# Layer 1 experts and shared expert of a two-layer gated cross-attention and MoE network in one block instead of two

**Profiler page.** One profiled execution on the slowest core, in us unless ns is written; L12 is line 12 of the kernel. 1 busy time (PEld: TensorE's weight loads), 2 busy tenths in 40 slices (PEclk: granted clock), 3 DMA queues, 4 the chain that ended last, 5 costly groups with the idle time before them and its releaser, 6 DMA issues. The chain is left out here.

```text
span 1582.0 us, 35780 instructions
## 1 busy us (share of the span) xinstructions
PE 1410.8 (89%) x9141; PEld 1172.2 (74%) x9142; DVE 827.1 (52%) x2386; ACT 750.9 (47%) x2268; POOL 473.2 (30%) x735
## 2 busy tenths in 40 slices
PE   6998688489999999993799999999649999995998
PEld 5675466389999999992566666666449999994887
DVE  3676588534443344431688888888532232321344
ACT  2222133244444444441798988989514434342232
POOL 1100378601111111113234544543321221213454
PEclk9999699689999999996999999999769999997999
DMA  3228211221111111113545546544132222222443
GB/s 94 66 64 283 72 67 71 103 70 46 46 50 50 46 46 46 46 43 107 193 149 194 183 150 199 177 149 166 51 130 70 73 69 70 71 68 70 128 139 115
DMA packets 106788, 159.41 MB, mean 101 GB/s; under 512 B 14410, under 2 KB 70964, under 8 KB 106484
## 3 DMA queue, kind: packets, MB, share of 16 engines
q1 hardware_dynamic: 81548, 99.15, 19.2%
q0 software_dynamic: 19104, 52.19, 10.1%
q10 hardware_dynamic: 6088, 7.52, 1.4%
HBM read 79.38 MB, written 45.88 MB: 79 GB/s over the span
## 5 line engine op out<-in xcount | busy, mean ns | idle before, releaser
L1115 PE MATMUL e_up_ps<-sb_e_xt,sb_v_spec 128*128 128x128 f32 x3408 | 407.3, 276 | 0.0
L1115 PEld LDWEIGHTS e_up_ps<-sb_e_xt,sb_v_spec 128*128 128x128 f32 x3408 | 395.6, 193 | 0.1
L1018 POOL DMA_DIRECT2D expert_rows<-sb_e_out x142 | 109.1, 768 | 586.6 <-DVE sb_e_out L1082 584.3
L1126 PE MATMUL e_out_ps<-sb_ffn,sb_e_h 128*128 x1136 | 268.9, 380 | 1.7 <-DVE sb_e_out L1082 1.7
L1126 PEld LDWEIGHTS e_out_ps<-sb_ffn,sb_e_h 128*128 128x128 f32 x1136 | 205.0, 190 | 24.4 <-issue 2.5
L1329 ACT ACTIVATE sb_v_spec<-d_s_ps,sb_d_neg_max 128x256 f32<-128x256 f32 x384 | 181.9, 513 | 2.0 <-DVE sb_d_neg_max L1441 1.9
L1441 DVE TENSOR_REDUCE sb_d_neg_max<-d_s_ps 128x2 f32<-128x512 f32 x256 | 167.4, 682 | 27.8 <-PE d_s_ps L1517 25.0
L1034 ACT COPY sb_e_xt<-e_xt_ps 128x256 f32<-128x256 f32 x142 | 52.8, 372 | 228.7 <-PE e_xt_ps L1101 228.7
L1082 DVE TENSOR_TENSOR sb_e_out<-e_out_ps,sb_down_bias 128x256 f32<-128x256 f32 x142 | 60.2, 424 | 193.3 <-PE e_out_ps L1126 193.3
L1071 DVE SCALAR_TENSOR_TENSOR sb_e_h<-e_up_ps,sb_e_up_cols,sb_e_act_out 128x128 f32<-128x128 f32 x284 | 80.0, 345 | 144.4 <-PE e_up_ps L1115 144.4
L996 DVE COPY sb_v_spec<-sb_ffn 128x1024 f32 x142 | 98.5, 694 | 91.2 <-issue 87.4
(11 more groups left out here) (244 smaller groups left out, 2089.5 us busy)
## 6 DMA issues: line engine op xcount, KB each, us to landing
sb_e_xg<-routed_rows SPq DMA_DIRECT2D x142, 128.0 KB, 2.0
expert_rows<-sb_e_out POOLq DMA_DIRECT2D x142, 128.0 KB, 2.1
sb_d_k_stack<-sb_ffn SPq DMA_DIRECT2D x64, 256.0 KB
sb_d_q_stack<-sb_ffn SPq DMA_DIRECT2D x64, 256.0 KB
sb_ffn<-L_ffn_W SPq DMA_DIRECT2D x24, 512.0 KB, 10.3
sb_ffn<-L_ffn_ew SPq DMA_DIRECT2D x16, 512.0 KB, 5.6
sb_ctx_in<-ctx SPq DMA_DIRECT2D x16, 256.0 KB, 2.8
sb_x<-x SPq DMA_DIRECT2D x16, 256.0 KB, 3.0
```

The source lines that it names most:

```text
L1018: pool.dma_start(g.expert_out[layer][ds((s - 2) * P, P), :], out[p][:])\
L1115: k = nc.tensor.matmul(up_ps[u][q][:, f * P:(f + 1) * P], up_w[q][:, at:at + P], xt[q][:, c, :], start=c == 0, stop=c == KD - 1)
L1126: k = nc.tensor.matmul(out_ps[:, 0:D], h[p][:, f, :], w[:, ds(e, 1), at:at + D], start=f == 0, stop=f == KF - 1)
```

**Starting point.**

| | us |
|---|---|
| median of 3 executions | 1585.78 (1581.06 to 1586.83) |
| profiled execution, its own time | 1583.68 |
| its span in the profile | 1582.0 |
| TensorE busy over the span | 1410.8 (89%) |
| VectorE, ScalarE, GpSimd busy | 827.1, 750.9, 473.2 |
| from 1434 us to the end: span, TensorE busy | 148.00, 126.30 |
| from 1441 to 1456 us: span, TensorE busy, granted clock | 15.00, 1.38, 0.56 |
| from 1467 to 1508 us: span, TensorE busy, granted clock | 41.00, 41.00, 1.00 |

**Computes.**

```python
x = x + tanh(g_ffn[0]) * L0_ffn(layernorm(x), ...)
x = x + tanh(g_xattn[1]) * L1_xattn(layernorm(x), ctx, ctx, ...)
x = x + tanh(g_ffn[1]) * L1_ffn(layernorm(x), ...)

def L1_ffn(x, ...):                       # 8 experts, top 2, hidden width 512
    flat = x.reshape(-1, 256)
    probs = softmax(flat @ router_w + router_b)
    top_w, top_i = top_k(probs, 2)
    top_w = top_w / sum(top_w)
    comb = zeros_like(probs).at[arange(T)[:, None], top_i].set(top_w)
    shared = gelu(flat @ sw1 + sb1) @ sw2 + sb2
    h = gelu(einsum('td,edh->eth', flat, ew1) + eb1)
    eo = einsum('eth,ehd->etd', h, ew2) + eb2
    return shared + einsum('te,etd->td', comb, eo)
```

**Change tried.** The shared expert becomes a class, `Shared`, whose methods are called inside the block of `experts(..., 1)`. Each engine goes from its expert work to its shared work with no barrier. The shared weights are loaded by GpSimd's queue at the block's head and no longer by SyncE's; the shared biases are loaded and turned there too, ahead of the first expert tile. TensorE turns the rows of shared batch 0 during the last expert steps. The shared output banks are the banks that held the experts' first products, and the row, hidden and gather buffers lie in room that the experts' weight copies leave free. On GpSimd a drain after the copy of the indices is replaced by a semaphore and a small addition. GpSimd still waits for all expert stores before its first gather.

```diff
@@ experts, layer 1 @@
         @block.sync
-            if layer:
-                for half in range(2):
-                    load_expert1(sp, io, g, 2 * E, half)
             skewed(sp, 2, body, tiles)
+            if layer:
+                sh.sync(sp)
         @block.gpsimd
+            if layer:
+                sh.gpsimd_weights(pool)
             skewed(pool, 2, body, tiles)
             for p in range(2):
                 pool.wait_ge(stored[p], 16 * ((tiles + 1 - p) // 2))
+            if layer:
+                sh.gpsimd(nc, pool)
         @block.scalar
             load_biases(act, io, g, layer)
+            if layer:
+                sh.scalar_biases(act)
             act.preload_act_table(ACT.Gelu if layer else ACT.Silu)
...
             skewed(act, 2, body, tiles)
+            if layer:
+                sh.scalar(nc, act)
         @block.vector
             nc.vector.tensor_copy(up_cols[:], xt_ps[:, 0:ups * E * KF]).then_inc(bias_ready, 1)
+            if layer:
+                sh.vector_bias(nc, dve)
...
             skewed(dve, 2, body, tiles)
+            if layer:
+                sh.vector(nc, dve)
         @block.tensor
                                 g.ident[0:ups * E * KF, 0:ups * E * KF]).then_inc(bias_turned, 1)
+            if layer:
+                sh.tensor_bias(nc, pe)
             pe.wait_ge(bias_ready, 1)
...
                         k.then_inc(up_done, 1)
+                if layer and isinstance(s, int) and s == tiles:
+                    sh.tensor_turn(nc, pe, 0, 0)
                 if active(s, 2, tiles):
...
             skewed(pe, 2, body, tiles)
+            if layer:
+                sh.tensor(nc, pe)
@@ the shared expert: GpSimd @@
-                    nc.gpsimd.tensor_copy(idx[p][:], g.packed_i[:, ds(s * (KD * TOPK), KD * TOPK)])
-                    pool.drain()
+                nc.gpsimd.tensor_copy(self.idx[p][:], g.packed_i[:, ds(s * (KD * TOPK), KD * TOPK)])\
+                    .then_inc(self.idx_ready, 1)
+                pool.wait_ge(self.idx_ready, s + 1)
+                nc.gpsimd.tensor_tensor(self.passed[:], g.zero_i[0:1, 0:1], g.zero_i[0:1, 0:1], ALU.add)
                     for i in range(KD * TOPK):
                         pool.indirect_dma_start(
@@ the shared expert: biases @@
+    def scalar_biases(self, act):
+        act.dma_start(self.bias_rows[:], self.io["L1_ffn_sb1"].rearrange("(k p) -> k p", p=P))\
+            .then_inc(self.bias_in, 16)
+        act.dma_start(self.down_bias[:, 0, :], over_partitions(self.io["L1_ffn_sb2"], D)).then_inc(self.bias_in, 16)
+    def tensor_bias(self, nc, pe):
+        pe.wait_ge(self.bias_in, 16 * 2)
+        nc.tensor.transpose(self.up_ps[0][0][:, 0:KF], self.bias_rows[:], self.g.ident[0:KF, 0:KF])\
+            .then_inc(self.bias_turned, 1)
@@ main @@
             if upto > 7: experts(nc, io, g, 1)
-        if upto > 8: shared_expert(nc, io, g)
```

More of the change, by code:

```diff
@@ L136, in load_expert1 @@
 def load_expert1(sp, io, g, twice_e, half):
-    shared = isinstance(twice_e, int) and twice_e == 2 * E
     at = twice_e * ((KD * F + KF * D) // 2) + half * (KD * F)
     k, n = ((KD, F), (KF, D))[half]
[L141 to L145, removed]
+    src = io["L1_ffn_ew2" if half else "L1_ffn_ew1"].rearrange("e (k p) n -> p (e k) n", p=P)
+    src = src[:, ds(twice_e * (k // 2), k), :]
     sp.dma_start(g.ffn_flat[:, ds(at, k * n)].rearrange("p (k n) -> p k n", k=k), src).then_inc(g.ffn1_in, 16)
@@ L956, in vector, with __init__, sync, body @@
         v.tensor_tensor(g.share[:, 1, :], g.share[:, 0, :], self.expd, ALU.mult)
+class Shared:
+    def __init__(self, m, io, g, xt_ps, out_ps):
+        at = E * (KD * F + KF * D)
+        self.io, self.g, self.xt_ps, self.out_ps = io, g, xt_ps, out_ps
+        self.w1 = g.ffn_flat[:, at:at + KD * F].rearrange("p (k n) -> p k n", k=KD)
+        self.w2 = g.ffn_flat[:, at + KD * F:at + KD * F + KF * D].rearrange("p (k n) -> p k n", k=KF)
+        room = Carved(g.v_flat, 2 * KD * F)
+        self.xg, self.xt = ([room.take(KD, n) for p in range(2)] for n in (D, S))
+        self.h, self.eo = ([room.take(n, S) for p in range(2)] for n in (KF, KD * TOPK))
+        self.bias_rows = m.sb("s_bias_rows", [KF, P])
+        self.up_bias, self.down_bias = m.sb("s_up_bias", [P, KF]), m.sb("s_down_bias", [P, 1, D])
+        self.out = m.sb("s_out", [P, KD, D])
+        self.passed = m.sb("s_passed", [1, 1], i32)
+        self.idx = [m.sb(f"s_idx{p}", [P, KD * TOPK], i32) for p in range(2)]
+        self.up_ps = [[m.bank(f"s_up_ps{p}{i}") for i in range(2)] for p in range(2)]
+        self.bias_in, self.bias_turned, self.bias_ready, self.w_in, self.idx_ready = (
+            m.sem("s_" + n) for n in ("bias_in", "bias_turned", "bias_ready", "w_in", "idx_ready"))
+        self.xg_loaded = [m.sem(f"s_xg_loaded{p}") for p in range(2)]
+        self.gathered = [m.sem(f"s_gathered{p}") for p in range(2)]
+        (self.xt_done, self.xt_copied, self.up_done, self.h_ready, self.out_done, self.rows_used, self.x_ready,
+         self.stored) = (m.sem("s_" + n) for n in ("xt_done", "xt_copied", "up_done", "h_ready", "out_done",
+                                                   "rows_used", "x_ready", "stored"))
+    def sync(self, sp):
+        g = self.g
+        def body(s, p):
+            if active(s, 0):
+                if not isinstance(s, int) or s >= 2:
+                    sp.wait_ge(self.xt_done, s - 1)
+                sp.dma_start(self.xg[p][:], g.routed[ds(s * S + E * REGION, S), :]
+                             .rearrange("(t p) d -> p t d", p=P)).then_inc(self.xg_loaded[p], 16)
+        skewed(sp, 2, body)
+    def gpsimd_weights(self, pool):
+        for dst, name in ((self.w1, "L1_ffn_sw1"), (self.w2, "L1_ffn_sw2")):
+            pool.dma_start(dst, rows(self.io[name])).then_inc(self.w_in, 16)
+    def gpsimd(self, nc, pool):
+        g = self.g
+        def body(s, p):
+            if active(s, 0):
+                if not isinstance(s, int) or s >= 2:
+                    pool.wait_ge(self.rows_used, s - 1)
+                nc.gpsimd.tensor_copy(self.idx[p][:], g.packed_i[:, ds(s * (KD * TOPK), KD * TOPK)])\
+                    .then_inc(self.idx_ready, 1)
+                pool.wait_ge(self.idx_ready, s + 1)
+                nc.gpsimd.tensor_tensor(self.passed[:], g.zero_i[0:1, 0:1], g.zero_i[0:1, 0:1], ALU.add)
+                for i in range(KD * TOPK):
+                    pool.indirect_dma_start(
+                        self.eo[p][:, i, :], None, g.expert_out[1],
+                        bass.IndirectOffsetOnAxis(ap=self.idx[p][:, i:i + 1], axis=0))\
+                        .then_inc(self.gathered[p], 16)
+        skewed(pool, 2, body)
+    def scalar_biases(self, act):
+        act.dma_start(self.bias_rows[:], self.io["L1_ffn_sb1"].rearrange("(k p) -> k p", p=P))\
+            .then_inc(self.bias_in, 16)
+        act.dma_start(self.down_bias[:, 0, :], over_partitions(self.io["L1_ffn_sb2"], D)).then_inc(self.bias_in, 16)
+    def scalar(self, nc, act):
+        g = self.g
+        act.wait_ge(self.bias_ready, 1)
+        def body(s, p):
+            if active(s, 1):
+                b = s - 1
+                if not isinstance(b, int) or b >= 2:
+                    act.wait_ge(self.out_done, b - 1)
+                for f in range(KF):
+                    if f % 2 == 0:
+                        act.wait_ge(self.up_done, b * 2 + f // 2 + 1)
+                    k = nc.scalar.activation(self.h[1 - p][:, f, :],
+                                             self.up_ps[1 - p][f // 2][:, f % 2 * S:(f % 2 + 1) * S],
+                                             ACT.Gelu, bias=self.up_bias[:, f:f + 1])
+                k.then_inc(self.h_ready, 1)
+            if active(s, 0):
+                act.wait_ge(self.xt_done, s + 1)
+                nc.scalar.copy(flat(self.xt[p]), self.xt_ps[:]).then_inc(self.xt_copied, 1)
+            if active(s, 2):
+                b = s - 2
+                act.wait_ge(self.x_ready, b + 1)
+                act.dma_start(self.io["out"][:, ds(b * KD, KD), :], g.x[:, ds(b * KD, KD), :])\
+                    .then_inc(self.stored, 16)
+        skewed(act, 2, body, peel=4)
+        act.wait_ge(self.stored, 16 * B)
+    def vector_bias(self, nc, dve):
+        dve.wait_ge(self.bias_turned, 1)
+        nc.vector.tensor_copy(self.up_bias[:], self.up_ps[0][0][:, 0:KF]).then_inc(self.bias_ready, 1)
+    def vector(self, nc, dve):
+        g = self.g
+        dve.wait_ge(self.bias_in, 16 * 2)
+        def body(s, p):
+            if active(s, 2):
+                b = s - 2
+                dve.wait_ge(self.gathered[p], filled(b, p, 16 * KD * TOPK))
+                for k in range(TOPK):
+                    for t in range(KD):
+                        xb = g.x[:, ds(b * KD + t, 1), :]
+                        last = nc.vector.scalar_tensor_tensor(
+                            xb, self.eo[p][:, t * TOPK + k, :], g.share[:, k, ds(b * KD + t, 1)], xb,
+                            ALU.mult, ALU.add)
```

(102 more changed lines are left out.)

**Forecast.** Two nearly level chains through the shared expert, TensorE's products and GpSimd's gathers, were taken to set the end. Gains of 17.2 + 0.5 less 1.5 us made 16 us, so 1569.5 us, range 1564 to 1578.

**After the run.** Faster: a run takes 1.3% less time than it did.

The changed kernel takes 1564.32 us (median of 4, 1564.14 to 1565.82) against 1585.2 us before (median of 4, one execution more than the three of the table above), a ratio of 0.9867 with a 95% interval of 0.9843 to 0.989. The profiled execution has a span of 1564.1 us.

What follows compares the result with a forecast made beforehand.

Steps and rivals of the forecast that it cites:

- The seam: Between the last expert product and shared batch 1: without barrier, load and transpose there, batch 1 starts 17.2 us earlier, near 1445.9.
- GpSimd follows: Shared expert's gathers: without the drain, GpSimd starts near 1444 and needs about 5.7 us a batch, falling behind TensorE's 7.34.
- The tail: End of the shared expert: GpSimd's tail wait for the last gathers goes, saving some 0.5 us.
- the two chains: Shared expert: TensorE at 7.34 us a batch and GpSimd's gathers at 7.5 run nearly level; GpSimd ends last, by little.
- The head: Before the first expert tile: two more loads, a transpose and a copy cost some 1.5 us.
- The other rival: Loads moved to the head hold back the experts by over 20 us and slow their loop: near 1592 us; no separate chance.
- the rival: Shared expert: gathers keep 7.5 us a batch and only their earlier start counts, near 1579 us; chance 0.15.
- The sum: Whole change: 17.2 for the seam plus 0.5 for the tail minus 1.5 at the head, 16 us gained.

**Why the prediction was right, and which steps of it missed.**

The main cause: without the barrier the shared expert's first products follow the last expert product at once, and GpSimd, freed of its drains, gathers a batch in 5.4 us where TensorE takes 7.34 to multiply it, so TensorE keeps the whole lead. In the traces the stretch from the last expert product to the first product of shared batch 1 shrank from 24.89 to 6.85 us. Neither half does it alone:

| us, median | with drains | drains replaced |
|---|---|---|
| two blocks with a barrier | 1584.22 (the kernel before) | 1582.65 |
| one block | 1587.51 | 1564.32 (the change) |

**The seam, forecast 17.2 us earlier: held.** It measured 18.04. The first product of shared batch 1 was forecast to come one product at full clock, a Gelu and a copy behind the last expert product, and each ran as long as its row in the old trace (3.62 us, 0.84 for the half of the Gelu that ends behind the product, and 0.59). Two small slips made the forecast short: its terms add up to a start at 1445.7 us and not at the 1445.9 it used, and one of them, 0.4 us for the transpose of batch 0, does not belong there, since the transpose ran ahead of the last expert product, for 0.60 us. With the barrier alone put back the kernel took 1577.19 us, 12.9 more than the changed one: the first shared product then started 9.6 us later, behind 9.47 us in which TensorE stood idle, and ran 6.32 us instead of 3.62. The granted clock of the 15 us around the seam was 0.56 before, so it was mostly at its lower level of 1.2 GHz, and 1.00 after, 2.4 GHz throughout. The Trainium skill, "TensorE: Matmul & The Clock Gate", section "What's actually happening", states that the throttled clock is the default and that activity releases it. The traces agree at this seam: before the change the granted clock was 1.00 from 1420 to 1441 us, 0.50 from 1449 to 1456, behind the idle stretch, and 1.00 again from 1463.

**GpSimd follows, at 5.7 us a batch: held.** It measured 5.4 where nothing held it, and TensorE kept 7.34 us a batch to the end. The router's scatters, which already had the semaphore form, were the right rows to price it from. The Trainium skill, "GPSIMD Engine Reference", section "2.1 Instruction dispatch", says to put a wait on the producer's completion semaphore between a GpSimd instruction and a later one that reads partitions another of its cores wrote. No run here tests that ordering, but the traces price it: from the start of the copy of the indices to the first gather it is 0.62 us with the wait and the small addition (1445.06 - 1444.44), while the drain took 1.9 to 3.5 us directly behind four gathers, and 6.2 to 6.8 us where it was the first one after the experts.

**The tail, forecast 0.5 us: 0.95 in the trace.** VectorE had waited 1.22 us for the last gathered rows before the change, and does not after it. With only the drain replaced in the old two blocks, the kernel took 1582.65 us for 1584.22, a ratio of 0.9989 with an interval that reaches 1.0003, so the two chains, TensorE's products and GpSimd's gathers, were nearly level before.

**The head, forecast to cost 1.5 us: 2.2 in this trace.** TensorE stood idle for 3.27 us for the shared down bias before the first tile. The 2.2 us also hold the 0.60 us of the transpose of batch 0. Four other traces of kernels with the merged head reach the last expert product after 278.2 to 278.5 us, against 277.4 and 277.6 with the old head, so about 1 us is the usual cost. And it is not the bias alone: with the bias turned after the first expert product the kernel took 1565.96 us, no less, and its trace reached the last expert product after 277.8 us, since the rows of the second tile landed only 3.3 us after the first transpose had started. The other rival, that the loads moved to the head would hold the experts back by more than 20 us, is ruled out by the same 2.2 us, which are all that the change added up to the last expert product.

**The step that missed is the price of the rival: "the gathers keep 7.5 us a batch and only their earlier start counts, near 1579 us".** With all drains back in the one block the kernel took 1587.51 us. Two things were wrong in it. The larger one: the gathers had no earlier start. The first drain, behind the last stores, held the first gather to 11.9 us after the start of the last expert product, nearly as late as the barrier did (12.2). With this one drain alone the kernel took 1573.94 us. The smaller one: 7.5 us was too short a pace, for the old kernel too. From its first gather to its last the kernel before took 7.93 us a batch; the sum that gave 7.5 left out 4.2 us in which GpSimd waited for VectorE, and spread the idle time over sixteen batches though the first had no long drain. With all drains back it was 8.05 us, which cost 1.9 us over the phase. With drains in every batch but the first the kernel took 1583.85 us: its first gather came early, but its first drain took 6.48 us and gave that lead back, and the batches behind took 8.0 us each, more than TensorE's 7.34. Once the gathers are last, VectorE waits for them (79.3 us in that run), ScalarE's queue has the output store ahead of the next Gelu and waits for VectorE (49.0 us), and TensorE waits for ScalarE. So the replaced drain, which the prediction priced at 10 us (1579 with it, 1569.5 without), is worth 23: it decides whether the change brings 20 us or nothing.

**The sum, 16 us forecast, and 1569.5 us as the time.** In the traces the changed stage, from the end of attention to the end of the span, lost 16.8 us, near what the terms said. The medians differ by 20.9, or 19.9 with the kernel before at 1584.22, and this part of the outcome was not forecast: 1564.32 us lies only 0.3 above the lower end of the range of 1564 to 1578, and that it lies inside is partly luck. The two executions with a trace differ by 17.9 us, of which 1.1 lies ahead of the changed stage; the attention stage there, whose code is the same, ended anywhere from 1159.7 to 1168.3 us in the traces of these kernels. The other 2 to 3 us are differences between executions of one kernel (the one of the changed kernel with a trace took 1565.82 us, the slowest of its four), and why the others were faster stays open.

**What to carry to other kernels.**

Where two chains run nearly level, price a seam's removal on both: what one engine gains at a barrier is kept only if the other also starts earlier and runs faster than the first. Take the pace of a chain from its first operation to its last, not from the busy and idle time of one group: here the group gave 7.5 us a batch and the chain took 7.93. Before a barrier goes, look for drains on the engine that issues DMAs, since the first of them held the gathers back as much as the barrier had. And read the in-order queues between the two chains: a store that sits in ScalarE's queue ahead of the next activation turns a late gather into an idle TensorE.

**What the runs showed of the hardware.**

- A drain on GpSimd waited far longer than for its own copy. The first one after the experts took 6.15 and 6.84 us before the first gather, though the semaphores of the last expert stores had already been received, and 6.48 us when it stood behind the gathers of batch 0 instead. Later ones took 1.9 to 3.5 us directly behind four gathers. In the kernel before, GpSimd stood idle for 0.85 us after the first copy, behind the barrier and with no gather outstanding, and for 1.10 us in the batch where it had waited 2.98 us for VectorE before its copy. What makes the first drain long was left open.
- With the barrier, GpSimd's first instruction came 8.3 us after the start of its last store (1449.40 - 1441.10), and with one drain instead of the barrier 8.4 us (1449.63 - 1441.26). The barrier's wait may thus be mostly such a drain; that was not isolated.
- A gather's row of 0.96 us is not its transfer: the rows landed 2.76 us after the start of the last gather's row. The Trainium skill, "Perfetto Trace Analysis", section "DMA Instruction — SWDGE (GPSIMD)", says that the profiled end is where the descriptors are written and not where the data has moved, and the trace agrees.
- With a drain in every batch the gathers took 7.93 us a batch behind the barrier and 8.05 in one block, where the drains behind gathers took up to 3.5 us instead of up to 3.3. What lengthens them was left open.
